# Operands of 64 and 96 rows in layer 1 filled with zero rows to 128, one transpose of T_b for both turns

## What was changed

The arena's rows beside the 64-row tiles of xi and z, and beside the 96-row tile xn, are set to zero, and the matmuls of in_proj, x_proj and c1 read all 128 rows, with zero rows in the weights. u = yn * z is written over z, whose tile has zero rows below. The dt matmul reads all 128 rows of T_b with weights that are zero for the other orientation's half. T_b is transposed once as 128 rows, in the first eight turns, and ScalarE writes both orientations' parts of XB with one copy. w_ds and k_ds are put in xb. For each sample GpSimd zeroes the rows below xn again, for which the next sample's in_proj waits.

```diff
@@ -79,7 +79,7 @@
 WEIGHTS = [
     ("cols", (128, NCOL), F32), ("pair_w", (128, NPAIR * C), F32), ("pair_m", (128, NPAIR * C), F32),
     ("pair_wt", (128, NPAIR * C), F32), ("pair_mt", (128, NPAIR * C), F32),
-    ("w_in", (C, 448), F32), ("w_xp", (128, 512), F32), ("w_dt", (128, 2 * E), F32), ("w_ds", (K, E), F32),
+    ("w_in", (128, 448), F32), ("w_xp", (128, 512), F32), ("w_dt", (128, 4 * E), F32), ("w_ds", (K, E), F32),
     ("w_c1", (128, 2 * 384), F32), ("w_c3", (128, 3 * C), F32), ("w_se1", (C, 48), F32), ("w_se2", (48, C), F32),
     *((f"w_{n}{i}", (C + 1, C + (n == "q")), F32) for i in (2, 3) for n in "qkvm"), ("w_ff2", (C, C), F32), ("r_b2_2", (1, C), F32),
     ("w_1_2", (C, HID), F32), ("w_2_2", (128, 3 * C), F32),
@@ -136,8 +136,8 @@
         W = {n: sb(n, [shape[0], shape[1]]) for n, shape, _ in WEIGHTS
-             if not n.startswith(("pair", "w_1_", "w_2_", "r_"))}
-        KC = {n: sb(n, [shape[0], shape[1]], dt) for n, shape, dt in CONSTS}
+             if not n.startswith(("pair", "w_1_", "w_2_", "r_", "w_ds"))}
+        KC = {n: sb(n, [shape[0], shape[1]], dt) for n, shape, dt in CONSTS if n != "k_ds"}
         b2r = {2: sb("b2r2", [128, C]), 3: sb("b2r3", [128, C])}
         w1q = {2: sb("w1q2", [C, HID], F8), 3: sb("w1q3", [C, HID], F8)}
         w2q = {2: sb("w2q2", [128, 3 * C], F8), 3: sb("w2q3", [128, 3 * C], F8)}
@@ -160,6 +160,7 @@
         xa = sb("xa", [C, L])
         xb = sb("xb", [C, L])
+        W["w_ds"], KC["k_ds"] = xb[0:K, 0:E], xb[0:K, HL:HL + 128]
         arena = sb("arena", [128, 25 * L])
         laid = {}
@@ -202,6 +203,11 @@
         def rows(i, n=1, p=128):
             return arena[0:p, int(i * L):int((i + n) * L)]
+
+
+        def full(i):
+            return rows(i, 1, 128)
+
         def wh(ap):
             return ap.rearrange("p (h w) -> p w h", w=HW)
@@ -222,7 +228,7 @@
         DLT = rows(18.5, 1.5).rearrange("p (i d e) -> p i d e", i=4, d=2)
         y34 = [rows(20), rows(21, 1, EB)]
         YS = rows(23, 1.5).rearrange("p (c e) -> p c e", c=NCH)
-        u = [rows(4), rows(5, 1, EB)]
+        u = z
         t3 = rows(15, 1, C)
         s_x, s_u, s_t, s_D, s_Dp, s_V, s_S, s_a, s_q, s_g = (rows(6 + i) for i in range(10))
         s_h, s_o, s_sum = rows(18.5), rows(17.5), [rows(20), rows(21, 1, EB)]
@@ -395,7 +401,9 @@
                 yield from group_norm("g1", s)
                 yield "in"
                 pe.wait_ge(ev["g1_xn"], s + 1)
-                xn = rows(20, 1, C)
+                if s:
+                    pe.wait_ge(ev["xn_zero"], s)
+                xn = full(20)
                 for i, (dst, m) in enumerate(((pa, 128), (pb, 128), (pa, 128), (pb, 64))):
                     if i >= 2:
@@ -413,14 +421,13 @@
                 for h, cs in halves:
                     for t in range(2):
                         mm(ps3[t][:, cs], W["w_xp"][:, t * 128:(t + 1) * 128], xi[0][:, cs], start=True, stop=False)
-                        mm(ps3[t][:, cs], W["w_xp"][0:EB, 256 + t * 128:256 + (t + 1) * 128], xi[1][:, cs],
+                        mm(ps3[t][:, cs], W["w_xp"][:, 256 + t * 128:256 + (t + 1) * 128], full(3)[:, cs],
                            start=False, stop=True).then_inc(ev["proj"], 1)
                 yield from parts("proj", 4)
                 for i in range(TURNS):
                     turn, n = i // NCH, s * TURNS + i
-                    g = slice(64 * turn, 64 * turn + 64)
-                    p, q = pa[:, i % 2 * HL:i % 2 * HL + E], pb[:, i % 2 * HL:i % 2 * HL + 2 * E + 64]
+                    p, q = pa[:, i % 2 * HL:i % 2 * HL + 256], pb[:, i % 2 * HL:i % 2 * HL + 2 * E + 128]
                     if i >= 2:
                         pe.wait_ge(ev["d_xb"], n - 1)
@@ -431,14 +438,16 @@
                         pe.wait_ge(ev["tc_sb"], s * 2 + 2)
                     if i == NCH:
                         pe.wait_ge(ev["x_wh"], s * 2 + 2)
-                    xA, xB = (xi, xw)[turn]
+                    xA, xB = (xi[0], xw[0])[turn], (full(3), xw[1])[turn]
+                    m = (128, EB)[turn]
                     pe.transpose(p[:, 0:128], chunk(xA, i % NCH), KC["k_id"][:, :])
-                    pe.transpose(p[:, 128:E], chunk(xB, i % NCH), KC["k_id"][0:EB, 0:EB]).then_inc(ev["d_tr"], 1)
+                    pe.transpose(p[:, 128:128 + m], chunk(xB, i % NCH), KC["k_id"][0:m, 0:m]).then_inc(ev["d_tr"], 1)
                     if i >= 2:
                         pe.wait_ge(ev["d_ex"], n - 1)
-                    pe.transpose(q[:, 2 * E:2 * E + 64], chunk(T_b[g, :], i % NCH), KC["k_id"][g, g])
-                    mm(q[:, 0:2 * E], chunk(T_b[g, :], i % NCH), W["w_dt"][g, :], start=True, stop=True).then_inc(ev["d_mm"], 1)
+                    if turn == 0:
+                        pe.transpose(q[:, 2 * E:2 * E + 128], chunk(T_b, i), KC["k_id"][:, :])
+                    mm(q[:, 0:2 * E], chunk(T_b, i % NCH), W["w_dt"][:, turn * 2 * E:(turn + 1) * 2 * E], start=True, stop=True).then_inc(ev["d_mm"], 1)
                     yield "dt"
                 pe.wait_ge(ev["d_ex"], s * TURNS + TURNS)
@@ -512,7 +521,7 @@
                     d, e, m = j // 2, (0, 128)[j % 2], (128, EB)[j % 2]
                     g = slice(64 * (d // 2), 64 * (d // 2) + 64)
                     for h, cs in halves:
-                        last = mm(pa[0:m, cs], W["w_dt"][g, d % 2 * E + e:d % 2 * E + e + m], T_b[g, cs], start=True, stop=True)
+                        last = mm(pa[0:m, cs], W["w_dt"][g, d // 2 * 2 * E + d % 2 * E + e:d // 2 * 2 * E + d % 2 * E + e + m], T_b[g, cs], start=True, stop=True)
                     last.then_inc(ev["s_mm"], 1)
                     pe.wait_ge(ev["s_dv"], s * NT + j + 1)
                     with pe.Fori(0, N) as n:
@@ -552,7 +561,7 @@
                         if m == 0:
                             pe.wait_ge(ev["lm_u"], s * 2 + h + 1)
                         mm(ps3[m][:, cs], W["w_c1"][:, m * 128:(m + 1) * 128], u[0][:, cs], start=True, stop=False)
-                        last = mm(ps3[m][:, cs], W["w_c1"][0:EB, 384 + m * 128:384 + (m + 1) * 128], u[1][:, cs],
+                        last = mm(ps3[m][:, cs], W["w_c1"][:, 384 + m * 128:384 + (m + 1) * 128], full(1)[:, cs],
                                   start=False, stop=True)
                     last.then_inc(ev["c1_mm"], 1)
                     yield "c1"
@@ -757,7 +766,9 @@
                     act.wait_ge(ev["d_tr"], n + 1)
                     fn(XB[:, i, 0:E], pa[:, i % 2 * HL:i % 2 * HL + E], ACT.Copy).then_inc(ev["d_xb"], 1)
                     act.wait_ge(ev["d_mm"], n + 1)
-                    fn(XB[:, i, E:256], pb[:, i % 2 * HL + 2 * E:i % 2 * HL + 2 * E + 64], ACT.Copy)
+                    if i < NCH:
+                        both = pb[:, i % 2 * HL + 2 * E:i % 2 * HL + 2 * E + 128]
+                        fn(XB[:, i:TURNS:NCH, E:256], both.rearrange("p (t n) -> p t n", t=2), ACT.Copy)
                     if i >= 4:
                         act.wait_ge(ev["d_v"], n - 3)
@@ -1281,6 +1292,9 @@
                     o(v.tensor_copy(w1q[i][:, :], xa[:, (i - 2) * HID:(i - 1) * HID], saturate=False))
                     o(v.tensor_copy(w2q[i][:, :], z[0][:, (i - 2) * 3 * C:(i - 1) * 3 * C], saturate=False))
                 o(v.memset(XN[:, :, C:C1], 1.0))
+                o(v.memset(full(20)[C:128, :], 0.0))
+                for i in (1, 3):
+                    o(v.memset(full(i)[EB:128, :], 0.0))
                 dve.wait_ge(ev["amax_tr"], 1)
                 o(v.reduce_max(flag_f[0:1, 4:5], pa[0:1, 0:128], AX))
                 o(v.tensor_scalar(flag_f[0:1, 4:5], flag_f[0:1, 4:5], 1.0, None, ALU.max))
@@ -1358,6 +1372,9 @@
                                     ALU.mult).then_inc(ev["d_v"], 1)
                 pool.wait_ge(ev["lm_st"], s + 1)
                 g.memset(rows(6, 4)[:, 0:3 * PW * PW], 0.0).then_inc(ev["pad_zero"], 1)
+                pool.wait_ge(ev["pad_zero"], s * 2 + 2)
+                g.memset(full(20)[C:128, :], 0.0).then_inc(ev["xn_zero"], 1)
+                pool.wait_ge(ev["xn_zero"], s + 1)
                 pool.wait_ge(ev["c2_act"], s * 3 + 3)
@@ -1466,18 +1483,19 @@
         out["pair_" + name] = np.where(use[:, :, None], a[c, d], f(0)).reshape(128, -1)
         out["pair_" + name + "t"] = np.where((use & (c != d))[:, :, None], a[d, c], f(0)).reshape(128, -1)
     win = i["L1_conv_in_proj_w"].T
-    out["w_in"] = np.concatenate([win[:, :128], win[:, 128:E], win[:, 128:]], axis=1)
+    out["w_in"] = np.zeros((128, 448), f)
+    out["w_in"][:C] = np.concatenate([win[:, :128], win[:, 128:E], win[:, 128:]], axis=1)
     xp = np.zeros((256, 2, K, Q), f)
     xpw = i["L1_conv_x_proj_w"]
     xp[:E, 0, :, 0:N] = xpw[:, R:R + N].transpose(2, 0, 1)
     xp[:E, 0, :, N:N + R] = xpw[:, :R].transpose(2, 0, 1)
     xp[:E, 1, :, 0:N] = xpw[:, R + N:].transpose(2, 0, 1)
     out["w_xp"] = np.concatenate([xp[:128].reshape(128, 256), xp[128:].reshape(128, 256)], axis=1)
-    wdt = np.zeros((2, 2, Q, 2, E), f)
+    wdt = np.zeros((2, 2, Q, 2, 2, E), f)
```

(8 more changed lines are left out.)

## The computation

```python
xz = jnp.einsum('bchw,oc->bohw', x, in_proj_w)            # 96 rows contracted
xi, z = jnp.split(xz, 2, axis=1)
xi = silu(conv2d(xi, conv_w, conv_b, groups=E, pad=1))
xs = jnp.stack([xf, xf[..., ::-1], xt, xt[..., ::-1]], axis=1)   # four scan directions
dbc = jnp.einsum('bkcl,krc->bkrl', xs, x_proj_w)          # x_proj, 192 rows contracted
dlt = softplus(jnp.einsum('bkrl,kdr->bkdl', dlt, dt_proj_w) + dt_proj_b[None, :, :, None])
...
u = jnp.moveaxis(layernorm(ys), -1, 1) * z
t = relu(bn1(conv2d(u, c1_w, c1_b)))                      # c1, 192 rows contracted
t = relu(bn2(conv2d(t, c2_w, c2_b, groups=2 * E, pad=1)))
t = conv2d(t, c3_w, c3_b)
```

## The kernel as it stood

| | |
|---|---|
| median of 3 runs | 1339.88 us (1328.63 to 1344.13) |
| profiled execution | 1337.35 us, span 1335.6 us |
| TensorE busy | 939.0 us (70%), 3275 matmul records |
| VectorE busy | 690.7 us (52%) |
| ScalarE busy | 339.0 us (25%) |
| GpSimd busy | 116.7 us (9%) |
| mean granted TensorE clock | 0.787 |
| chain that ended last | PE 52%, DVE 29%, ACT 7%, issue 5% |
| one VectorE product of 128 x 1024 (L1023) | 1269 ns, 156 of them |

### Its profile

The page is one execution under the profiler, slowest core; times in us unless marked ns, Lnnn a source line. Parts: engine busy times, 40 slices in busy tenths (PEclk is TensorE's granted clock), DMA queues, the critical chain, the costliest instruction groups (busy, mean ns, idle before and its releaser), DMA issues.

```text
span 1335.6 us, 9402 instructions
## 1 busy us (share of the span) xinstructions
PE 939.0 (70%) x3275; PEld 435.7 (33%) x3275; DVE 690.7 (52%) x1204; ACT 339.0 (25%) x856; POOL 116.7 (9%) x95
## 2 busy tenths in 40 slices
PE   0079728897975269797975369797976378978455
PEld 0023203363323124264323214264323224652133
DVE  7076573025792942335793843335792832327543
ACT  0000213411104225421103225421103337312233
POOL 3000013100000014000000014000000103000000
PEclk9999857898997557899997559899996559955555
DMA  7667233122430041112440041112430000000000
GB/s 285 176 229 247 96 94 119 63 70 89 150 117 12 24 141 64 48 64 92 139 144 12 14 152 64 48 64 92 160 123 0 0 0 1 1 14 0 0 1 12
DMA packets 32159, 107.58 MB, mean 81 GB/s; under 512 B 5560, under 2 KB 6752, under 8 KB 32096
## 3 DMA queue, kind: packets, MB, share of 16 engines
q1 hardware_dynamic: 31648, 105.24, 24.2%
q10 hardware_dynamic: 448, 1.57, 0.4%
HBM read 102.08 MB, written 4.72 MB: 80 GB/s over the span
## 4 chain that ended last, share of the span: by engine, by line
PE 52%; DVE 29%; ACT 7%; issue 5%; SPq 4%; DMA 2%; POOL 0%; ACTq 0%; DVEq 0%; POOLq 0%
PE px L384 14%; DVE arena L1041 10%; PE pb L441 4%; DVE ring L1023 3%; PE pb L484 3%; SPq L302 2%; DMA ring<-pool_dram 2%; PE pa L470 2%; PE pc L582 2%; PE pb L485 2%; PE pc L607 1%; ACT arena L774 1%; PE pb L506 1%; PE pb L502 1%; PE pa L405 1%
## 5 line engine op out<-in xcount | busy, mean ns | idle before, releaser
L384 PE MATMUL px<-ring,wsym 128*96 128x512 f32 x624 | 314.7, 645 | 118.2 <-DVE ring L1023 118.1
L1023 DVE TENSOR_TENSOR ring<-rep,ring 128x1024 f32<-128x1024 f32 x156 | 196.1, 1269 | 74.0 <-DMA ring<-pool_dram 72.2
L384 PEld LDWEIGHTS px<-ring,wsym 128*96 128x96 f32 x624 | 101.3, 173 | 298.6 <-issue 194.2
L1041 DVE SCALAR_TENSOR_TENSOR arena<-arena,cols 128x1024 f32<-128x1024 f32 (+1 forms) x160 | 187.9, 1174 | 3.2
L1081 DVE TENSOR_TENSOR arena<-pa,k_tri 128x256 f32<-128x256 f32 x64 | 27.2, 425 | 164.9 <-PE pa L470 164.9
L1357 POOL TENSOR_TENSOR arena<-arena 128x384 f32<-128x384 f32 x64 | 70.1, 1098 | 165.8 <-ACT arena L764 165.7
L441 PE MATMUL pb<-w_dt,arena 64*128 64x384 f32 x128 | 62.4, 571 | 0.0
L840 ACT ACTIVATE arena<-arena,derived 128x1024 f32<-128x1024 f32 x12 | 14.9, 1239 | 149.4 <-DVE arena L1041 149.4
L563 PE MATMUL pa<-arena,w_c 128*96 128x512 f32 x48 | 33.0, 827 | 26.4 <-ACT arena L840 26.4
L617 PE MATMUL pc<-k_id,XN 128*96 128x128 f32 x64 | 22.3, 398 | 40.9 <-ACT XN L713 40.0
L713 ACT ACTIVATE XN<-XT,ln 128x96 f32<-128x96 f32 x128 | 47.5, 455 | 7.4 <-DVE ln L994 7.3
(11 more groups left out here) (225 smaller groups left out, 1355.5 us busy)
## 6 DMA issues: line engine op xcount, KB each, us to landing
ring<-pool_dram SPq DMA_DIRECT2D x156, 512.0 KB, 4.0
rep<-pool_dram SPq DMA_DIRECT2D x12, 512.0 KB, 4.8
pool_dram<-pooled SPq DMA_DIRECT2D x24, 128.0 KB, 2.5
rep<-pool_dram SPq DMA_DIRECT2D x8, 256.0 KB, 8.3
wsym<-pair_w_dram SPq DMA_DIRECT2D x3, 624.0 KB, 10.4
arena<-pair_m_dram SPq DMA_DIRECT2D x3, 624.0 KB, 10.9
arena<-pair_wt_dram SPq DMA_DIRECT2D x3, 624.0 KB, 11.5
arena<-pair_mt_dram SPq DMA_DIRECT2D x3, 624.0 KB, 12.5
```

The lines of the kernel that those rows point to most:

```text
L384: last = mm(px[0:C, cs], wsym[:, t * C:(t + 1) * C], slot(n)[:, cs], start=(t == 0), stop=(t == NPAIR - 1), skip_group_check=True)
L1023: v.tensor_tensor(slot(n), row(rep, PAIRS[t][1]), slot(n), mul).then_inc(ev["pair_pp"], 1)
L1041: ins = v.scalar_tensor_tensor(img(acc), src, w, img(acc), mul, add)
```

## Measured

Faster: a run takes 3.2% less time than it did.

The kernel after takes 1296.99 us (median of 4 runs, 1292.41 to 1299.83) against 1342.01 us of the kernel before, a ratio of 0.968 with a 95% interval of 0.960 to 0.975. The profiled execution after has a span of 1297.0 us; before it was 1335.6 us.

What follows compares the result with a forecast made beforehand. The prediction took TensorE to set the pace around the change, held at a low clock by 64-row operands. Its terms, 24 (x_proj) + 14 (dt) + 4 (transposes, copies) + 2 (c1) - 3 (setup) = 41 us, gave 1299 us, range 1278 to 1325.

Steps and rivals of the forecast that it cites:

- x_proj: Layer 1's x_proj: filled to 128 rows, sixteen records take 10 us, not 16; 6 us a sample, 24 us.
- c1: c1 of the last sample, wholly at the low clock: gives 2 us, since VectorE's taps bound the rest.
- the dt stretch: Layer 1's dt stretch: low clock ends earlier, 14 us; with transposes and copies left out, 18 us.
- The mechanism: Layer 1 matmuls: operands of 64 rows hold the clock at 0.50; filled to 128, it rises after some 4 us.
- halved the time of the later records: x_proj's sixteen records: four at the old pace, twelve at half of that, make 10 us.
- a low clock that ends some 8 us sooner: dt stretch: low clock could end some 8 us earlier, worth 3 to 4 us a sample, 14 us.
- the T_b transposes and copies left out: dt stretch: one transpose and one ScalarE copy vanish in eight turns of each sample; 1 us a sample, 4 us.
- a low clock of 12 to 15 us: dt stretch: the low clock was taken to last 12 to 15 us of it.
- The setup: Setup: three new VectorE zero fills cost at most 3 us; the GpSimd fill is off the path.
- u stands in z's place: Writing u in z's place: moves nothing.

## Review

### Why the prediction was right, and where its terms were not

The change filled operands of 64 and 96 rows in layer 1 with zero rows to 128, so that TensorE would leave its low clock in three stretches: x_proj (matmuls of 128 and 64 rows in turn), the dt stretch (sixteen turns of transposes and dt matmuls) and c1. The prediction was 1299 us and the kernel takes 1296.99 us. The mechanism was right for x_proj, where most of the gain is. That the total came out within 2 us is luck: the dt stretch was forecast far too large, and c1, x_proj and what stands behind x_proj too small.

- **The main cause: x_proj was held at the low clock by its 64-row matmuls.** The forecast was 6 us a sample, 24 us in all. In the traces x_proj takes 64.4 us before and 37.9 us after, 26.5 us less of the 38.6 us between the two spans. With this one matmul filled and all else as before the kernel took 1302.72 us beside 1345.38 us (four runs, two near 1294 us and two near 1312); with this one put back to 64 rows and all else as after it took 1328.9 us beside 1297. Both ways round it carries most of the gain. With x_proj's 64-row matmuls placed ahead of its 128-row ones and nothing filled, the granted clock stayed at 0.50 (1.2 GHz) through 7.1 us in which TensorE was fully busy with 64 rows, and rose to 1.00 (2.4 GHz) 4.0 to 5.6 us into the 128-row ones. The Trainium skill, in "TensorE: Matmul & The Clock Gate", "What you observe", says that the transition comes around 4 us into sustained matmul activity. For 128 rows the traces agree roughly, with 4 to 6 us; the mixture of 64 and 128 rows kept TensorE busy for 16 us in every sample and the clock stayed at 0.50.
- **Of the 6.6 us a sample in x_proj, about 2.3 us are not the clock's.** The prediction halved the time of the later records and left the early ones as they were. But at the same low clock pairs of records start 1.71 us apart when all have one row count and 2.00 us when 64 and 128 take turns. Eight pairs give 2.3 us; the clock gives the other 4.3.
- **The step that failed is the size of the dt stretch: 18 us forecast, nothing measurable in the total.** The forecast had 3 to 4 us a sample for a low clock that ends some 8 us sooner, and 1 us a sample for the T_b transposes and copies left out. In the traces the stretch is 2.0, 4.0 and 1.1 us shorter in samples 0, 1 and 3 and 0.5 us longer in sample 2, 6.7 us in all. With the dt stretch put back alone the kernel took 1296.97 us (1290.28 to 1303.42), no different from 1296.99 (1292.41 to 1299.83): 18 us is excluded, the traces' 6.7 us is not. The forecast took a low clock of 12 to 15 us, which the kernel before had in samples 3 and 1 (11.9 and 15.8 us), for that of all four: in samples 0 and 2 it lasted only 5 to 6 us before, with layer 0's matmuls of 128 rows between the turns, and 5 and 9 us after. In sample 1 it fell to 6.3 us, but the dt stretch's own filling was not needed for that: with only x_proj filled it lasted 6.4 us there, with all but the dt stretch changed 6.2 us. In sample 3, where it did end 9 us sooner, the turns ran into the next limit: TensorE waited 1.5 us for the norm that feeds layer 2, which VectorE ended 6.6 us into the stretch in place of 5.1, and the clock was at 0.50 again near 1070 us.
- **The transposes left out in the second orientation's turns were free.** The forecast gave 1 us a sample for eight T_b transposes and eight ScalarE copies less. In those turns T_b's 64 rows lie on partitions 64 to 127 and the x transpose's on 0 to 63, and the two ran beside each other. In the kernel before (timeline, start us, us, engine, line) they start 0.01 us apart, and a turn takes 1.17 us, from 235.89 to 237.06:

```profile
235.89 0.33 PE L435 MATMUL pa<-k_id,arena 128*128 128x128 f32 x1
236.15 0.28 PE L436 MATMUL pa<-k_id,arena 64*128 64x64 f32 x1
236.16 0.27 PE L440 MATMUL pb<-k_id,arena 64*128 64x64 f32 x1
236.27 0.86 PE L441 MATMUL pb<-w_dt,arena 64*128 64x384 f32 x2
237.06 0.33 PE L435 MATMUL pa<-k_id,arena 128*128 128x128 f32 x1
```

  After, without that transpose, a turn takes 1.16 us, from 1081.37 to 1082.53:

```profile
1081.37 0.27 PE L443 MATMUL pa<-k_id,arena 128*128 128x128 f32 x1
1081.58 0.27 PE L444 MATMUL pa<-k_id,arena 64*128 64x64 f32 x1
1081.78 0.91 PE L450 MATMUL pb<-w_dt,arena 128*128 128x384 f32 x2
1082.53 0.27 PE L443 MATMUL pa<-k_id,arena 128*128 128x128 f32 x1
```

  Turns of the first orientation do get shorter, from 1.23 to 0.98 us at the high clock, and nothing is left out of them; what differs is that all their operands now have 128 rows.
- **c1, the convolution behind the scan, was given 2 us; from its start to the se matmuls behind c3 it took 8.9 us less**, 4.5 us of it in the last sample, where c1 to c3 falls from 26.5 to 17.7 us while c3 to the se matmuls grows from 23.0 to 27.3, since VectorE's taps, the products of the depthwise convolution c2 between c1 and c3, set that end (eight of them take 10.5 us, and TensorE waits 7.1 to 7.5 us ahead of each part of c3). In the last sample the fill is not needed for it: with x_proj alone filled c1 to c3 took 18.3 us, since c1 began at the high clock.
- **The setup cost 5.4 us where at most 3 were allowed.** Each of the three fills takes 0.91 us and comes 0.28 us behind the one before it, 3.6 us in all; the rest is mostly DMA that landed later (VectorE's waits for layer 0's operands are 56.9 us in all, 55.4 before), which two other kernels with the same fills have less of (the first in_proj at 157.1 and 157.8 us, against 160.3).
- **That u stands in z's place moves nothing, nor does the fill of in_proj from 96 rows**: from in_proj, the projection ahead of x_proj, to x_proj it is 175.0 us before and 174.3 us after. 96 rows did not hold the clock down: in the kernel before, the first in_proj began at 0.50 (154.94 us), kept TensorE fully busy with 96-row records, and the clock rose to 1.00 after 4.4 us.

So the terms forecast, 41 us, became 38.7 us in the traces (and 45 us by the medians): 11.3 us less for dt and 2.4 us less for the setup, against 6.9 us more for c1, 2.5 us in x_proj and 1.9 us behind it. What stays open is the last sample's scan part. Of the six kernels profiled, all with the same scan parts, two take 60.8 and 61.4 us for it, with the clock low for 10 us of its dense part (all but the dt stretch changed, and only x_proj filled). The other four take 70.4 to 70.9 us, with the clock low for some 30 us of it (before, after, x_proj alone put back, and x_proj reordered). One profile of each doesn't say how often either happens, or whether the change moves it; it is some 10 us between two executions, more than the dt stretch gained.

### What to carry to other kernels

Where TensorE is fully busy and the granted clock stays at 0.50, look at how many rows its operands have. Filling a 64-row operand to 128 rows of zeros cost one 0.91 us fill and took 25.5 us out of x_proj's four stretches, which were long, dense and entered at the low clock (43 us of 1345 by the medians, of which the traces tie only these 25.5 us, and 1.9 us behind them, to the fill). Try the fill on such a stretch alone first: the rest of this change gave some 16 us without it and 6 us, within the spread, on top of it, and its dt part nothing that could be measured. Operands of 96 rows needed no fill here.

### What the runs showed of the hardware that was not expected

- Matmuls of 64 and 128 rows in turn left the clock where it was: the last sample's c1 ran for 24 us at 0.50 in the kernel before and for 13 us at 1.00 in the one with only x_proj filled, with the same instructions. Records of 96 rows alone (the first in_proj before) saw it rise after 4.4 us.
- Changing the row count from one matmul to the next costs time at either clock: 2.00 against 1.71 us for two 512-column fp32 records at the low one, 1.05 against 0.86 us at the high one.
- VectorE's norm steps on 128 x 8 elements take 0.17 us, and 0.79 to 0.94 us where GpSimd's product runs beside them. In the norm at the start of the last dt stretch three of five meet one after the change, and one did before; of the kernel after:

```profile
1063.98 0.17 DVE L1003 TENSOR_SCALAR ln<-ln 128x8 f32<-128x8 f32 x1
1064.08 1.97 POOL L1371 TENSOR_TENSOR arena<-arena 128x384 f32<-128x384 f32 x2 [0.36 <-ACT arena L775]
1064.19 0.91 DVE L1004 TENSOR_TENSOR ln<-ln 128x8 f32<-128x8 f32 x1
```

- Two transposes of 64 rows on different halves of the partitions start 0.01 us apart, so one of them was free here.
